# One-hots of four items in one comparison, weights in a second product, block numbers packed four to a word

**Trace summary.** The page is one execution under the profiler, slowest core; times in us unless marked ns, Lnnn a source line. Parts: engine busy times, 40 slices in busy tenths (PEclk is TensorE's granted clock), DMA queues, the critical chain, the costliest instruction groups (busy, mean ns, idle before and its releaser), DMA issues.

```text
span 13353.1 us, 125380 instructions
## 1 busy us (share of the span) xinstructions
PE 4890.7 (37%) x21827; PEld 4684.4 (35%) x21827; DVE 5385.9 (40%) x23724; ACT 159.2 (1%) x324; POOL 10047.3 (75%) x11144
## 2 busy tenths in 40 slices
PE   3333333333333333333333323333333434343433
PEld 3333333333333333333333323333333333333333
DVE  4433333333333333333333344444444433333334
ACT  0000000000000000000000000000000000000000
POOL 7777777777777777777777767777777677777776
PEclk5555555555555555555555555555555555555555
DMA  2111111111111111111111111111111111111111
GB/s 57 26 26 26 26 26 26 37 26 26 26 26 26 31 30 28 26 26 26 26 26 26 26 34 26 26 26 26 26 26 26 34 26 26 26 26 26 26 26 31
DMA packets 367942, 373.86 MB, mean 28 GB/s; under 512 B 183492, under 2 KB 199115, under 8 KB 366872
## 3 DMA queue, kind: packets, MB, share of 16 engines
q0 software_dynamic: 333184, 341.98, 13.7%
q1 hardware_dynamic: 33542, 23.26, 0.6%
q10 hardware_dynamic: 1170, 8.13, 0.2%
HBM read 352.45 MB, written 23.25 MB: 28 GB/s over the span
## 4 chain that ended last, share of the span: by engine, by line
POOL 74%; issue 22%; POOLq 2%; DVE 1%; PE 1%; DMA 0%; DVEq 0%; ACT 0%; SPq 0%; ACTq 0%
POOL msg L359 73%; POOL index L343 1%; POOLq L357 1%; POOLq L358 0%; PE sums L459 0%; POOLq L343 0%; PE sums L530 0%; DMA msg<-table,index 0%; DVE nodes L848 0%; POOLq L351 0%; DVE nodes L920 0%; DVE sum_f L906 0%; DVE sum_f L913 0%; POOLq L348 0%; DVE hot L826 0%
## 5 line engine op out<-in xcount | busy, mean ns | idle before, releaser
L359 POOL DMA_INDIRECT msg<-table,index x8328 | 7883.5, 947 | 2466.6 <-issue 2465.4
L459 PE MATMUL sums<-msg,hot 128*128 128x64 f32 (+1 forms) x20820 | 4620.0, 422 | 8197.7 <-DMA msg<-table,index 6637.8
L459 PEld LDWEIGHTS sums<-msg,hot 128*128 128x128 f32 x20820 | 4493.0, 332 | 8338.3 <-issue 7991.7
L826 DVE TENSOR_SCALAR hot<-iota_p,edge_c 128x128 f32<-128x128 f32 x10410 | 4199.8, 404 | 0.2
L848 DVE TENSOR_TENSOR nodes<-nodes,sums 128x64 f32 x10410 | 2222.8, 214 | 1592.4 <-issue 1149.8
L820 DVE COPY edge_c<-edge_t 128x32 f32 (+1 forms) x655 | 119.9, 183 | 5820.4 <-PE sums L459 5788.2
L359 POOL DMA_INDIRECT msg<-in_x,index x2082 | 1973.2, 948 | 616.1 <-issue 615.5
L845 DVE TENSOR_TENSOR degree<-degree,sums 128x1 f32 x2082 | 307.9, 148 | 368.1 <-issue 224.4
L343 POOL CAST index<-src_t 128x16 int32 (+1 forms) x524 | 120.8, 231 | 94.7 <-DMA table<-nodes 93.1
L558 ACT ACTIVATE nodes<-zero 128x7936 f32<-128x7936 f32 x4 | 27.3, 6817 | 5111.9 <-DVE nodes L879 2662.9
L394 POOL TENSOR_TENSOR mean<-nodes,rstd 128x256 f32 (+1 forms) x62 | 37.8, 613 | 62.7 <-PE stage L522 34.0
(11 more groups left out here) (106 smaller groups left out, 425.4 us busy)
## 6 DMA issues: line engine op xcount, KB each, us to landing
msg<-table,index POOLq DMA_INDIRECT x8328, 2.4
msg<-in_x,index POOLq DMA_INDIRECT x2082, 2.4
table<-nodes ACTq DMA_DIRECT2D x2, 1536.0 KB, 5.5
table<-nodes SPq DMA_DIRECT2D x2, 1536.0 KB, 5.1
table<-nodes ACTq DMA_DIRECT2D x2, 1280.0 KB, 6.3
table<-nodes SPq DMA_DIRECT2D x2, 1280.0 KB, 5.1
table<-nodes ACTq DMA_DIRECT2D x2, 768.0 KB, 6.2
table<-nodes SPq DMA_DIRECT2D x2, 768.0 KB, 4.5
```

The lines of the kernel that those rows point to most:

```text
L359: pool.indirect_dma_start(msg[:, q * CH + j, 0:D], None, table[layer], bass.IndirectOffsetOnAxis(index[:, q % IDX, j:j + 1], axis=0)).then ...
L459: mm = nc.tensor.matmul(sums[k][:, j % GROUP * width:(j % GROUP + 1) * width], hot[:, j, :], msg[:, q * CH + j, 0:width], start=True, stop ...
L826: h = nc.vector.tensor_scalar(hot[:, j % AHEAD, :], iota_p[:, :], c[:, 0:1], c[:, 1:2], ALU.is_equal, ALU.mult)
```

**Starting point.**

| what | before |
|---|---|
| time, median of three runs (range) | 13356.99 us (13355.1 to 13357.15) |
| the profiled execution: its time, its span | 13354.91 us, 13353.1 us |
| busy GpSimd (POOL) | 10047.3 us, 75% |
| busy VectorE (DVE) | 5385.9 us, 40% |
| busy TensorE matmuls (PE) | 4890.7 us, 37% |
| busy ScalarE (ACT) | 159.2 us, 1% |
| granted TensorE clock | 0.504 |

**Task.**

```python
for _ in range(3):                                   # weighted rounds
    msgs = edge_weight[:, None] * x[src]
    x = segment_sum(msgs, dst, num_segments=15625)
    acc = acc + x
x = layernorm(x0 + acc / 4)
h = relu(sage(x, W_self1, W_neigh1, b1))             # unweighted rounds
x = layernorm(x + sage(h, W_self2, W_neigh2, b2))
# sage(h): agg = segment_sum(h[src], dst); deg = segment_sum(1, dst)
#          h @ W_self + (agg / max(deg, 1))[:, None] @ W_neigh + b
```

**Change tried.** The one-hots of four items are written by one comparison over 128x512 elements. In the three weighted layers a second instruction multiplies them in place by the four items' weights; in the two other layers it is left out, and the weights are no longer set to 1 ahead of them. The four block numbers of a bank are packed at the start into one 32-bit word, seven bits each; VectorE loads one word for a bank and takes each number out with a shift and a mask. The copy of the next chunk's columns now stands ahead of the wait for the chunk's first bank. The loop covers eight chunks in place of two.

```diff
-            def one_hot(j, last=False):
-                c = edge_c[:, j // CH % 2, j % CH, :]
-                h = nc.vector.tensor_scalar(hot[:, j % AHEAD, :], iota_p[:, :], c[:, 0:1], c[:, 1:2], ALU.is_equal, ALU.mult)
-                if j % GROUP == GROUP - 1 or last:
-                    h.then_inc(hots_ready, 1)
+            def one_hots(q, k, n):
+                dst_rel = edge_c[:, q % 2, k * GROUP:k * GROUP + n, 0]
+                return nc.vector.tensor_tensor(hot[:, k * GROUP:k * GROUP + n, :], iota_p[:, :].unsqueeze(1).to_broadcast([P, n, P]),
+                                               dst_rel.unsqueeze(2).to_broadcast([P, n, P]), ALU.is_equal)
+            def weigh(layer, c, q, k, n):
+                dve.wait_ge(hots_made, c * (CH // GROUP) + (layer * GROUPS + k + 1))
+                h = hot[:, k * GROUP:k * GROUP + n, :]
+                w = edge_c[:, q % 2, k * GROUP:k * GROUP + n, 1]
+                return nc.vector.tensor_tensor(h, h, w.unsqueeze(2).to_broadcast([P, n, P]), ALU.mult)
...
-                        item_regs[0:1, bass.ds(c * CH + k * LOADS, LOADS)], engines=[mybir.EngineType.DVE],
+                        item_regs[0:1, bass.ds(c * (CH // GROUP) + k, 1)], engines=[mybir.EngineType.DVE],
...
+                def add(c, j, four):
+                    group = (four >> j % GROUP * BITS) & ((1 << BITS) - 1)
+                    dve.wait_ge(added, c * CH + (layer * ITEMS + AHEAD + j))
...
-                    s = (nodes[:, to, bass.ds(group, 1), :] if isinstance(to, int) else
-                         nodes[:, bass.ds(to, 1), bass.ds(group, 1), :].rearrange("p l g d -> p (l g) d"))
+                    s = flat[:, bass.ds(group + to * G, 1), :]
                     nc.vector.tensor_tensor(s, s, got[:, 0:D].unsqueeze(1), ALU.add).then_inc(added, 1)
...
+                def chunk(c, q, n, upcoming):
+                    for k in range(-(-n // GROUP)):
+                        four = load(c, k)
+                        if k == 0 and upcoming:
+                            columns(layer, c + 1, (q + 1) % 2)
+                        dve.wait_ge(bank_done, c * (CH // GROUP) + (layer * GROUPS + k + 1))
+                        ahead = max(min(GROUP, upcoming - k * GROUP), 0)
+                        for j in range(min(GROUP, n - k * GROUP)):
+                            add(c, k * GROUP + j, four)
+                            if ahead and j == 0:
+                                made = one_hots(q + 1, k, ahead)
+                                if weighted:
+                                    made.then_inc(hots_made, 1)
+                            if ahead and j == 1 and weighted:
+                                made = weigh(layer, c + 1, q + 1, k, ahead)
+                            if ahead and j == weighted:
+                                made.then_inc(hots_ready, 1)
...
+            dve.wait_ge(regs_copied, 1)
+            link(nc.vector.tensor_copy(regs_four, regs_i[:, 0::GROUP]))
+            for k in range(1, GROUP):
+                link(nc.vector.scalar_tensor_tensor(regs_four, regs_i[:, k::GROUP], k * BITS, regs_four,
+                                                    ALU.logical_shift_left, ALU.bitwise_or))
+            dve.sem_inc(regs_packed, 1)
...
-            link(nc.vector.memset(edge_t[:, :, 1], 1.0))
```

More of the change, by code:

```diff
@@ L43 @@
 GROUPS = CHUNKS * (CH // GROUP) + 1
-LOADS = 4
+BITS = 7
 COUNT_P, COUNT_F = 125, E // 125
@@ L53 @@
 assert CHUNKS % 2 == 0 and 0 < TAIL <= GROUP and EXTRAS_AT < RCH and AHEAD == CH and RING % GROUP == 0
+assert G <= 1 << BITS and GROUP * BITS < 31 and SLOTS % GROUP == 0 and RCH % 2 == 0
 assert STEPS % 2 == 1 and CHUNKS >= 4 * STEPS
@@ L86, in build_program @@
         nodes = sb("nodes", [P, 4, G, D])
-        degree = sb("degree", [P, G])
+        degree = sb("degree", [P, 1 << BITS])
         src_t = sb("src_t", [P, SLOTS], U16)
         edge_t = sb("edge_t", [P, SLOTS, 2])
-        item_regs = sb("item_regs", [1, SLOTS], U16)
+        item_regs = sb("item_regs", [1, SLOTS // GROUP], I32)
         index = sb("index", [P, IDX, CH], I32)
@@ L127, in build_program @@
         iota_i = turned[:, 1, 0:P].bitcast(I32)
-        regs_i = turned[0:SETS, 1, P:P + P // 2].bitcast(U16)
+        regs_i = turned[0:SETS, 1, P:2 * P].bitcast(I32)
+        regs_four = turned[0:SETS, 1, 2 * P:2 * P + P // GROUP].bitcast(I32)
         room = nodes[:, 1, :, :].rearrange("p g d -> p (g d)")
@@ L187, in build_program @@
             sem(n) for n in ("counted", "rows_known", "regs_ready", "regs_T", "regs_copied", "regs_in"))
+        regs_packed = sem("regs_packed")
         rel_done, rel_T, tab_done = sem("rel_done"), sem("rel_T"), sem("tab_done")
@@ L196, in build_program @@
         cols_in = sem("cols_in")
-        hots_ready = sem("hots_ready")
+        hots_made, hots_ready = sem("hots_made"), sem("hots_ready")
         bank_done = sem("bank_done")
@@ L579, in _ @@
             nc.scalar.activation(regs_i, stage[2][0:SETS, 0:P], ACT.Copy).then_inc(regs_copied, 1)
-            act.wait_ge(regs_copied, 1)
-            act.dma_start(item_regs[0:1, :].rearrange("r (k p) -> r k p", k=SETS), regs_i).then_inc(regs_in, 16)
+            act.wait_ge(regs_packed, 1)
+            act.dma_start(item_regs[0:1, :].rearrange("r (k p) -> r k p", k=SETS), regs_four).then_inc(regs_in, 16)
             act.wait_ge(extra_T, 1)
@@ L821, in columns @@
                 dve.wait_ge(cols_in, chunk + (layer * (CHUNKS + 1) + 1))
-            def one_hot(j, last=False):
-                c = edge_c[:, j // CH % 2, j % CH, :]
-                h = nc.vector.tensor_scalar(hot[:, j % AHEAD, :], iota_p[:, :], c[:, 0:1], c[:, 1:2], ALU.is_equal, ALU.mult)
-                if j % GROUP == GROUP - 1 or last:
-                    h.then_inc(hots_ready, 1)
-            def add_layer(layer, to, degrees):
+            def one_hots(q, k, n):
+                dst_rel = edge_c[:, q % 2, k * GROUP:k * GROUP + n, 0]
+                return nc.vector.tensor_tensor(hot[:, k * GROUP:k * GROUP + n, :], iota_p[:, :].unsqueeze(1).to_broadcast([P, n, P]),
+                                               dst_rel.unsqueeze(2).to_broadcast([P, n, P]), ALU.is_equal)
@@ L832, in add_layer @@
+            def weigh(layer, c, q, k, n):
[3 more added lines that the diff above has]
+                return nc.vector.tensor_tensor(h, h, w.unsqueeze(2).to_broadcast([P, n, P]), ALU.mult)
+            def add_layer(layer, to, weighted, degrees=False):
                 width = D + 1 if degrees else D
+                flat = nodes[:, :, :, :].rearrange("p l g d -> p (l g) d")
@@ L843, in add @@
+                        min_val=0, max_val=(1 << GROUP * BITS) - 1,
+                        skip_runtime_bounds_check_because="four blocks, seven bits each, by construction")[1][0]
+                def add(c, j, four):
+                    group = (four >> j % GROUP * BITS) & ((1 << BITS) - 1)
+                    dve.wait_ge(added, c * CH + (layer * ITEMS + AHEAD + j))
+                    got = sums[j // GROUP][:, j % GROUP * width:(j % GROUP + 1) * width]
                     if degrees:
@@ L864, in add_layer @@
-                columns(layer, 0, 0)
[L865 to L873, removed]
+                def chunk(c, q, n, upcoming):
[15 more added lines that the diff above has]
+                                made.then_inc(hots_ready, 1)
@@ new lines, in add_layer @@
+                columns(layer, 0, 0)
+                for k in range(CH // GROUP):
+                    made = one_hots(0, k, GROUP)
+                    if weighted:
+                        made.then_inc(hots_made, 1)
+                        made = weigh(layer, 0, 0, k, GROUP)
+                    made.then_inc(hots_ready, 1)
+                with dve.Fori(0, CHUNKS // RCH) as turn:
+                    for q in range(RCH):
+                        chunk(turn * RCH + q, q, CH, CH)
+                for c in range(CHUNKS // RCH * RCH, CHUNKS):
+                    chunk(c, c % RCH, CH, CH if c + 1 < CHUNKS else TAIL)
@@ L874, in add_layer @@
+                chunk(CHUNKS, CHUNKS % RCH, TAIL, 0)
                 dve.wait_ge(added, (layer + 1) * ITEMS + AHEAD)
@@ L877, in _ @@
                 dve.wait_ge(cleared, l + 1)
-                add_layer(l, l, False)
+                add_layer(l, l, True)
                 nc.vector.tensor_tensor(nodes[:, TOTAL, :, :], nodes[:, TOTAL, :, :],
@@ L881, in _ @@
                 dve.wait_ge(summed, l + 1)
-            add_layer(LIGHT - 1, TOTAL, False)
+            add_layer(LIGHT - 1, TOTAL, True)
             def totals(l, first, last):
@@ L925, in _ @@
             norm(0)
-            link(nc.vector.memset(edge_t[:, :, 1], 1.0))
             dve.wait_ge(cleared, 3)
-            add_layer(LIGHT, 0, True)
+            add_layer(LIGHT, 0, False, degrees=True)
             dve.wait_ge(deg_added, ITEMS)
-            link(nc.vector.tensor_scalar(rdeg[:, :], degree[:, :], 1.0, None, ALU.max))
```

(1 more changed line is left out.)

**Outcome.** New time over old: 1.0274, so slower.

The changed kernel takes 13722.55 us (median of 8 runs, 13714.89 to 13726.16) against 13356.72 us before (8 runs, 13355.1 to 13358.15): ratio 1.0274, 95% interval 1.0262 to 1.0285, or 366 us more. The forecast was 13348 us, between 13328 and 13385. The profiled execution took 13724.93 us, with a span of 13723.1 us, 370.0 us more than before.

The account below looks back on a forecast made before the run. GpSimd's gathers were taken to bound the kernel: 10,410 at 1.243 us, 12.94 of 13.35 ms. Savings inside layers counted nothing, layer ends saved 10 us, a hold of gathers added nothing: 13348 us, between 13328 and 13385.

Parts of the forecast that it names:

- GpSimd bounds the kernel, and VectorE has slack: Inside a layer: gathers and issue gaps make 96% of the waits; VectorE idles 5820.4 us before column copies, so savings there vanish.
- A layer's end on VectorE: Adds of the last 18 items: one load for four saves some 0.4 us per bank, 2 us a layer, 10 us in all.
- a cast held up beside another such instruction: At the chunk's boundary: a GpSimd cast took 6.49 us for two beside an 8.43 us VectorE instruction reading two SBUF operands.
- the rival with the hold: In three layers, multiplications with two SBUF operands hold gathers: up to 0.85 ms; half that, about 13770 us; chance 0.14.
- The other ground: Against the hold: casts come at the chunk's boundary, outside VectorE's work; no size of its own.

**Why the prediction was wrong.**

The main cause: in the three weighted layers the new multiplication by the weights reads both its inputs from SBUF, and a gather that GpSimd starts 0.05 to 0.54 us into one of these multiplications, which last 0.685 us, is held until near its end. GpSimd sets the pace of the kernel, so the holds add up one by one. During the 1,563 multiplications 1,389 gathers took more than 1.0 us; together they lasted 373.6 us longer than at the 0.943 us of the others. The gathers' busy time grew by 373.4 us, and the span by 370.0 us. With the weights read from PSUM instead (they changed places with the iota), and nothing else in the multiplication changed, the kernel took 13351.64 us, and the gathers were back at 947 and 948 ns.

Point by point:

- GpSimd bounds the kernel, and VectorE has slack, so that what it saves inside a layer is worth nothing: right. With the multiplication left out, VectorE's one-hots cost less than half of the 4199.8 us of before (1778.6 us), and the time moved by only 4 us, from 13355.89 to 13351.89 us.
- A layer's end on VectorE was to be shorter by about 2 us (0.4 us for each of five banks, as one load replaces four), 10 us in all: right in mechanism, too large. From TensorE's start on the last chunk to the end of the adds, the second layer's end went from 13.96 us (5277.88 to 5291.84) to 12.56 us (5520.41 to 5532.97), 1.4 us shorter. Over five layers the two kernels without holds (the weights in PSUM; no multiplication) gained 4.2 and 4.0 us, inside their ratios' intervals. In the second layer's end a bank that does not wait for TensorE gained the 0.4 us and a little more: four adds went from 2.68 to 2.25 us, the slower steps between two adds (0.30 us of idle time in place of 0.21, where the shifts and masks stand) already counted. But the second bank's four adds gained only 0.06 us, as the third bank's then waited 0.80 us for TensorE, and the last two adds with what follows them took 0.90 us in place of 0.79.
- The step that failed is the hold of the gathers, which the sum put at nothing. The multiplication's two SBUF inputs were seen, and so was a cast held up beside another such instruction. But the fact that no row showed a gather beside one was counted as if it spoke for the gathers, and the rival with the hold got a chance of 0.14. The trace of the kernel before did show it, in its start-up (timeline; start us, us, engine, instruction):

```profile
31.28 3.80 DVE L789 TENSOR_TENSOR nodes<-starts,nodes 128x2048 f32<-128x2048 f32 x1
...
32.11 3.80 POOL L359 DMA_INDIRECT msg<-in_x,index  x1 [0.30 <-issue]
...
35.11 2.29 DVE L791 TENSOR_REDUCE count<-nodes 128x128 f32<-128x2048 f32 x1
...
36.21 0.94 POOL L359 DMA_INDIRECT msg<-in_x,index  x1 [0.30 <-issue]
...
37.43 3.66 DVE L789 TENSOR_TENSOR nodes<-starts,nodes 128x2048 f32<-128x2048 f32 x1
...
38.70 3.22 POOL L359 DMA_INDIRECT msg<-in_x,index  x1 [0.30 <-issue]
```

  L789 compares `starts` with `nodes`, both in SBUF, and runs twice. A gather that starts 0.83 us into the first run takes 3.80 us, one that starts 1.27 us into the second takes 3.22 us, and both end 0.83 us after it; one that starts during the reduction of L791, which has one input, takes 0.94 us. The other ground, that casts fall outside VectorE's work within a layer, was beside the point: the gathers were what was held.
- The rival's size: a hold of half of each multiplication, put at 0.54 us, and about 13770 us were forecast for it. Measured were 373.4 us over 1,563 multiplications, 0.24 us of the 0.685 us that each lasts, and 13722.55 us.

Why 0.24 us: this is read from the timeline, and no run varied it. Nearly nine in ten multiplications caught a gather, each for 0.27 us on average. VectorE's work on four items repeats after 2.75 us in the second layer (multiplications at 3004.35 and 3007.10), and two gathers with one hold of 0.26 us take 2.76 us (3004.65 to 3007.41). A gather that has been held thus meets the next multiplication at the same point again: 926 of the 1,389 start 0.29 to 0.31 us into one. With the weights in PSUM, where nothing is held, it was 12 of the 102 gathers that started during a multiplication in 1,000 us of the second layer. Where the comparison was given two SBUF inputs as well (13846.82 us in one run), in the layers without the multiplication, only 11 gathers were held beside 40 comparisons in 206 us, and one comparison cost 0.06 to 0.11 us.

The Trainium skill, "SBUF — State Buffer", section "Who interferes with whom", says that a VectorE instruction with two SBUF inputs contends with a GpSimd instruction that reads SBUF, not with one that only writes it. The runs here agree with the first part, with 1.20 against 0.94 us for a gather, which reads its 128 indices from SBUF. The same section reports that `tensor_tensor` did not stall a DMA whose descriptors GpSimd makes, and infers that making them needs only the write interface of the two ports that VectorE and GpSimd share; for the gathers here, which fetch through an index in SBUF, the measurement differs, and it decides.

**What to carry to other kernels.**

Where GpSimd issues gathers and sets the pace, look at the memories of VectorE's inputs, not only at its slack: an instruction with both inputs in SBUF can stretch a gather that starts during it (from 0.94 to as much as 1.47 us in the layers here), and one input in PSUM took the whole cost away here. A wait like this stands in no idle column: the idle time before the gathers stayed at 2466.6 us and only their mean busy time rose, so compare the mean ns of the pacing instruction between two traces first. And when a rival's mechanism is seen on a neighbour of the instruction in question, the lack of a row on the instruction itself is no evidence against it: search the whole trace for one, the start-up too, where two gathers of 3.80 and 3.22 us stood here.

**What the runs showed of the hardware that was not expected.**

- A gather by GpSimd is held by a VectorE instruction with two SBUF inputs: 1.20 and 1.43 us against 0.94 us, the hold ending at the same point of that instruction whether the gather started 0.30 or 0.07 us into it. One that started 0.01 to 0.03 us in was not held, and the VectorE instruction took longer, up to 0.76 us in place of 0.69; one that started 0.56 us in or later met no hold. An instruction of the same shape and length with one input in PSUM holds none.
- Periodic work seems to lock in step with its own holds (read from the timeline, varied by no run): 1,389 held gathers for 1,563 multiplications, though gathers are 1.25 us apart and a multiplication lasts 0.69 us.
- One comparison over 128x512 elements took 683 ns, four of 128x128, each with its multiplication in the same instruction, 404 ns each.
